# Gate/up products P4 and P3 built from quarter products, mask spread by DMA, mask pieces halved

**Profiler page.** The page is one execution under the profiler, slowest core; times in us unless marked ns, Lnnn a source line. Parts: engine busy times, 40 slices in busy tenths (PEclk is TensorE's granted clock), DMA queues, the critical chain, the costliest instruction groups (busy, mean ns, idle before and its releaser), DMA issues.

```text
span 3642.1 us, 40872 instructions; the slowest of 8 cores (3625.3 to 3642.1 us)
## 1 busy us (share of the span) xinstructions
PE 3549.4 (97%) x16560; PEld 1616.7 (44%) x16560; DVE 1772.5 (49%) x1330; ACT 309.8 (9%) x355; POOL 167.9 (5%) x339
## 2 busy tenths in 40 slices
PE   5999999999999999999999999999999999989998
PEld 3444444444444444444444444444444444434443
DVE  5544444444444444444333356665433444456565
ACT  4100000000000000000011100000000000001111
POOL 1000000000000000000000000000000000000000
PEclk9999999999999999999999999999999999999999
DMA  8687777777777777776665555556667887999997
GB/s 234 121 151 146 137 140 140 141 142 137 145 150 138 140 142 138 143 139 106 103 116 97 94 98 108 104 130 160 137 133 162 196 183 180 206 235 232 239 237 209
DMA packets 126281, 554.35 MB, mean 152 GB/s; under 512 B 12688, under 2 KB 34704, under 8 KB 96272
## 3 DMA queue, kind: packets, MB, share of 16 engines
q0 software_dynamic: 43200, 304.11, 51.9%
q1 hardware_dynamic: 81168, 225.09, 20.2%
q10 hardware_dynamic: 1728, 22.55, 1.9%
HBM read 774.51 MB, written 81.26 MB: 235 GB/s over the span
## 4 chain that ended last, share of the span: by engine, by line
PE 91%; DMA 7%; DVE 1%; issue 1%; ACT 0%; POOL 0%; SPq 0%; DVEq 0%; POOLq 0%; ACTq 0%
PE pr L455 91%; DMA wb<-wd 4%; DMA xs<-x 1%; DMA wb<-wm 1%; DVE wb L794 0%; DVE bns L705 0%; PE pr L448 0%; ACT xn L569 0%; DMA xrb<-xc 0%; ACT xop L579 0%; PE pr L492 0%; ACT du2a L695 0%; DVE du2a L1041 0%; DVE du2a L1037 0%; ACT d L597 0%
## 5 line engine op out<-in xcount | busy, mean ns | idle before, releaser
L455 PE MATMUL pr<-xop,wb 128*128 128x512 f16 x11456 | 2479.3, 379 | 8.0 <-DVE wb L794 4.3
L455 PEld LDWEIGHTS pr<-xop,wb 128*128 128x128 bf16 x11456 | 1121.1, 98 | 1363.0 <-issue 17.6
L455 PE MATMUL pr<-hop,wb 128*128 128x512 bf16 x4816 | 1046.0, 380 | 29.7 <-DMA wb<-wd 29.7
L455 PEld LDWEIGHTS pr<-hop,wb 128*128 128x128 bf16 x4816 | 471.6, 98 | 603.9 <-issue 40.8
L745 DVE TENSOR_TENSOR wb<-wb,wb 128x4096 bf16<-128x4096 bf16 (+2 forms) x296 | 654.3, 2211 | 46.7 <-DMA wb<-wd 27.3
L865 DVE TENSOR_TENSOR u<-pr,u 128x1024 f32<-128x1024 f32 x142 | 173.9, 1224 | 872.3 <-PE pr L455 872.1
L865 DVE TENSOR_TENSOR c<-pr,u 128x1024 f32<-128x1024 f32 x84 | 102.9, 1225 | 272.3 <-PE pr L455 272.3
L382 POOL DMA_DIRECT2D wb<-wgu x172 | 91.3, 531 | 1939.3 <-PE pr L455 1882.3
L794 DVE TENSOR_TENSOR wb<-wb,me 128x2048 bf16<-128x2048 bf16 x64 | 143.7, 2287 | 61.7 <-DMA wb<-wm 61.7
L597 ACT ACTIVATE slb<-u,sgcol 128x512 f32<-128x512 f32 x84 | 56.1, 715 | 1167.5 <-DVE u L865 1167.5
L831 DVE TENSOR_REDUCE red<-mkb 128x32 f32<-128x1024 int32 x128 | 149.6, 1210 | 0.0
(11 more groups left out here) (60 smaller groups left out, 518.6 us busy)
## 6 DMA issues: line engine op xcount, KB each, us to landing
wb<-wgu POOLq DMA_DIRECT2D x172, 1024.0 KB, 11.7
mkb<-mask SPq DMA_DIRECT2D x128, 512.0 KB, 8.6
wb<-wd POOLq DMA_DIRECT2D x64, 896.0 KB, 10.5
wb<-wm POOLq DMA_DIRECT2D x32, 1024.0 KB, 8.5
prb<-part SPq DMA_DIRECT2D x64, 512.0 KB, 14.3
wb<-wd POOLq DMA_DIRECT2D x32, 960.0 KB, 13.7
part<-d SPq DMA_DIRECT2D x48, 512.0 KB, 4.6
hT<-hx SPq DMA_DIRECT2D x43, 512.0 KB, 7.6
```

The source lines that it names most:

```text
L455: ins = te.matmul(ps[:, m * 512:(m + 1) * 512], w[:, (m * kt + k) * 128:(m * kt + k + 1) * 128], x[:, k * 512:(k + 1) * 512], start=(first ...
```

**Starting point.**

| | before |
|---|---|
| median of 3 runs | 3643.2 us (3642.31 to 3647.7) |
| the profiled execution's time | 3643.84 us |
| its span (slowest core; all cores 3625.3 to 3642.1) | 3642.1 us |
| PE busy | 3549.4 us, 97% |
| PEld (weight loads) busy | 1616.7 us, 44% |
| DVE busy | 1772.5 us, 49% |
| ACT / POOL busy | 309.8 us / 167.9 us |
| chain that ended last | PE 91%, DMA 7%, DVE 1% |
| granted TensorE clock, mean of the cores | 0.992 to 0.995 of full speed |

**Computes.**

```
xn = layernorm(x)                              # x: 8192 x 4096, f32
s  = xn @ (weight * block_mask).T              # 4096 x 4096, a 0/1 mask in 32 x 32 blocks
h  = silu((xn @ w_gate.T) * s_gate) * ((xn @ w_up.T) * s_up)    # int weights, 4096 -> 11008
g  = silu((h @ w_down.T) * s_down)             # 11008 -> 4096
out = x + s * g
```

**Patch.** In the 42 gate/up groups 1 to 42, P4 = A22 x T4 and P3 = S4 x B22 are each split once more by the same scheme. A quarter product has 8 matmuls of 128 x 256, and there are seven, so 56 matmuls stand for 32. VectorE makes four sums of weight quarters (128 x 1024) per product; the sums of the input quarters are made once, in group 1, partly in place, and what they overwrite is saved to memory and read back before the masked product. Quarter products lie in half banks of PSUM tensors 2 and 3; ScalarE copies the first to tq, and VectorE adds the others up (o_a to o_d). Gate/up groups 1 to 42 no longer alternate PSUM pairs: the other five products use tensors 0 and 1. There is one h buffer where there were two. The mask pieces are 128 x 512, two buffers, eight pieces per group in four visits of two. The reduced mask goes to memory as bytes and is spread over the partitions by four DMAs, and the multiplications with it use four instructions of 1024 columns where there were two of 2048.

```diff
+QUART = (("w11", "x11", 0), ("s2", "t2", 2), ("s3", "t3", 3), ("w12", "x21", 4), ("s1", "t1", 7),
+         ("s4", "x22", 5), ("w22", "t4", 6))
+Q1, Q6, Q7, Q2, Q5, Q3, Q4 = range(7)
...
+def pl_at(n, s, i):
+    return 12 * (n - 1) + 6 * s + i + 1
+def l_no(n, s):
+    return 2 * (n - 1) + s
...
-        hx = [at(f"hx{i}", AC + 24576 + 4096 * i, 2048, BF16) for i in range(2)]
-        mkb = [at(f"mkb{i}", AC + 32768 + 4096 * i, 1024, I32) for i in range(2)]
+        hx = at("hx", AC + 20480, 2048, BF16)
+        tq = at("tq", AC + 20480, 256, F32)
+        mkb = [at(f"mkb{i}", AC + 24576 + 2048 * i, 512, I32) for i in range(2)]
+        me = at("me", AC + 24576, 4096, U8)
+        lsa = at("lsa", AC + 28672, 1024, BF16)
+        lsb = at("lsb", AC + 30720, 1024, BF16)
...
+        ext = [at(f"ext{i}", AC + 32768 + 12288 * i, 6144, F16) for i in range(2)]
...
+        half_bank = lambda i: pr[2 + i // 4][:, (i % 4) * 256:(i % 4 + 1) * 256]
...
                 def mask_piece(i):
-                    t, c = i // 4, i % 4
+                    t, c = i // 8, i % 8
                     if i >= 2:
                         sy.wait_ge(v_rd, i - 1)
                     sy.dma_start(mkb[i % 2][:, :],
-                                 d_mask[t * 128:(t + 1) * 128, c * 1024:(c + 1) * 1024]
+                                 d_mask[t * 128:(t + 1) * 128, c * 512:(c + 1) * 512]
                                  ).then_inc(mk_ld[i % 2], 16)
...
                     if n <= 32:
-                        mask_piece(4 * (n - 1))
-                        mask_piece(4 * (n - 1) + 1)
+                        mask_piece(8 * (n - 1))
+                        mask_piece(8 * (n - 1) + 1)
                     h_store(n - 1)
                     if n <= 32:
-                        mask_piece(4 * (n - 1) + 2)
-                        mask_piece(4 * (n - 1) + 3)
-                    if n == 36:
-                        sy.dma_start(e32[:, :], d_e32).then_inc(e_ld, 16)
+                        for i in range(2, 8):
+                            mask_piece(8 * (n - 1) + i)
...
+                    if n == 34:
+                        sy.wait_ge(v_bm, 1)
+                        sy.dma_start(d_bm, bmt[:, :]).then_inc(bm_st, 16)
+                        sy.wait_ge(bm_st, 16)
+                        sy.wait_ge(v_rd, 256)
+                        for i in range(4):
+                            sy.dma_start(me[32 * i:32 * i + 32, :].rearrange("p (k c) -> p k c", c=128),
+                                         bass.AP(d_bm.tensor, i * 128, [[0, 32], [512, 32], [1, 128]])
+                                         ).then_inc(me_ld[i], 16)
...
+                def quarters(n, s):
+                    q, wr, xr = ((P4, "A22", "T4"), (P3, "S4", "B22"))[s]
+                    w, x, e = wslot(n, wr), xop[XSLOT[xr]], ext[s]
+                    k = l_no(n, s)
+                    wq = {"w11": w[:, 0:1024], "w12": w[:, 1024:2048], "s3": w[:, 2048:3072],
+                          "w22": w[:, 3072:4096], "s2": lsb[:, :], "s1": lsa[:, :],
+                          "s4": w[:, 0:1024]}
+                    xq = {"x11": (x, 0, 512), "t1": (x, 256, 512), "x21": (x, 4096, 512),
+                          "x22": (x, 4352, 512), "t2": (e, 0, 256), "t3": (e, 2048, 256),
+                          "t4": (e, 4096, 256)}
+                    for i, (a, b, o) in enumerate(QUART):
+                        if i == Q1:
+                            if k >= 1:
+                                te.wait_ge(a_q, k)
+                            else:
+                                te.wait_ge(a_12, 1)
+                        elif i == Q6:
+                            if k >= 1:
+                                te.wait_ge(v_o, 7 * (k - 1) + 4)
+                            te.wait_ge(v_l, 4 * k + 2)
+                            if n == 1:
+                                te.wait_ge(v_q, 4 * s + 3)
+                        elif i == Q7:
+                            if n == 1:
+                                te.wait_ge(v_q, 4 * s + 1)
+                        elif i == Q2:
+                            if k >= 1:
+                                te.wait_ge(v_o, 7 * (k - 1) + 6)
+                            else:
+                                te.wait_ge(v_hb, 1)
+                        elif i == Q5:
+                            te.wait_ge(v_l, 4 * k + 3)
+                            if k >= 1:
+                                if s:
+                                    te.wait_ge(v_21, n)
+                                else:
+                                    te.wait_ge(v_12, n - 1)
+                        elif i == Q3:
+                            te.wait_ge(v_l, 4 * k + 4)
+                        elif n == 1:
+                            te.wait_ge(v_q, 4 * s + 4)
+                        t, off, st = xq[b]
+                        for kk in range(8):
+                            ins = te.matmul(half_bank(o), wq[a][:, kk * 128:(kk + 1) * 128],
+                                            t[:, off + kk * st:off + kk * st + 256],
+                                            start=(kk == 0), stop=(kk == 7))
+                        if i < 6:
+                            ins.then_inc(pl, 1)
+                    ins.then_inc(pt, 1)
...
+                            elif n <= N_MK0:
+                                te.wait_ge(v_w, n - 1)
...
+                        if kd == "gu" and q in (P4, P3):
+                            quarters(n, int(q == P3))
+                            continue
...
-                        if q == P1 and 37 <= n <= 40:
-                            mask_expand(n - 37)
...
+                        for i in range(2):
+                            k = l_no(n, i)
+                            sc.wait_ge(pl, pl_at(n, i, Q1))
+                            if i == 0:
+                                sc.wait_ge(h_st, 16 * n)
+                            if k >= 1:
+                                sc.wait_ge(v_o, 7 * (k - 1) + 5)
+                            sc.copy(tq[:, :], half_bank(0)).then_inc(a_q, 1)
...
+                def mask_two(n, i):
+                    if n <= 32:
+                        mask_red(8 * (n - 1) + 2 * i)
+                        mask_red(8 * (n - 1) + 2 * i + 1)
+                def wl(n, s):
+                    return wslot(n, ("A22", "S4")[s])
+                def l_3(n, s):
+                    w = wl(n, s)
+                    if s == 0:
+                        ve.wait_ge(v_s1, n)
+                    else:
+                        ve.wait_ge(v_s4, n)
+                    ve.tensor_tensor(w[:, 2048:3072], w[:, 0:1024], w[:, 2048:3072], ALU.subtract
+                                     ).then_inc(v_l, 1)
+                def l_2(n, s):
+                    w, k = wl(n, s), l_no(n, s)
+                    ve.wait_ge(v_l, 4 * k + 1)
+                    if k >= 1:
+                        ve.wait_ge(pl, pl_at(n, s, Q6) - 6)
+                    ve.tensor_tensor(lsb[:, :], w[:, 3072:4096], w[:, 2048:3072], ALU.subtract
+                                     ).then_inc(v_l, 1)
+                def l_1(n, s):
+                    w, k = wl(n, s), l_no(n, s)
+                    ve.wait_ge(v_l, 4 * k + 2)
+                    if k >= 1:
+                        ve.wait_ge(pl, pl_at(n, s, Q5) - 6)
+                    ve.tensor_tensor(lsa[:, :], lsb[:, :], w[:, 0:1024], ALU.add).then_inc(v_l, 1)
+                def l_4(n, s):
+                    w, k = wl(n, s), l_no(n, s)
+                    ve.wait_ge(v_l, 4 * k + 3)
+                    ve.wait_ge(pl, pl_at(n, s, Q1))
+                    ve.tensor_tensor(w[:, 0:1024], w[:, 1024:2048], lsb[:, :], ALU.subtract
+                                     ).then_inc(v_l, 1)
...
+                def q_sets(s):
...
...
+                hb = lambda a, b: pr[2 + a // 4][:, (a % 4) * 256:(a % 4) * 256 + (b - a) * 256]
+                def r_of(n, s):
+                    return u2_of(n) if s else u3
+                def o_a(n, s):
+                    k, r = l_no(n, s), r_of(n, s)
+                    ve.wait_ge(a_q, k + 1)
+                    if s:
+                        ve.wait_ge(v_w, n)
+                    else:
+                        ve.wait_ge(v_22, n)
+                    ve.tensor_tensor(r[:, 0:256], r[:, 0:256], tq[:, :], ALU.add).then_inc(v_o, 1)
+                def o_b(n, s):
+                    k, r = l_no(n, s), r_of(n, s)
+                    ve.wait_ge(pl, pl_at(n, s, Q7))
+                    ve.wait_ge(v_o, 7 * k + 1)
+                    ve.tensor_tensor(tq[:, :], hb(2, 3), tq[:, :], ALU.add).then_inc(v_o, 1)
+                    ve.wait_ge(v_o, 7 * k + 2)
+                    ve.tensor_tensor(r[:, 256:512], r[:, 256:512], tq[:, :], ALU.add).then_inc(v_o, 1)
+                    ve.wait_ge(v_o, 7 * k + 3)
+                    ve.tensor_tensor(tq[:, :], hb(3, 4), tq[:, :], ALU.add).then_inc(v_o, 1)
+                    ve.wait_ge(v_o, 7 * k + 4)
```

(154 more changed lines are left out.)

89 lines of the change are left out of this document (31 added, 58 removed).

**Outcome.** New time over old: 1.0683, so slower.

| | before | after |
|---|---|---|
| median | 3643.66 us (3642.31 to 3647.7, 4 runs) | 3905.66 us (3893.86 to 4251.69, 4 runs) |
| ratio | | 1.0683, 95% interval 1.0634 to 1.0733 |
| span of the profiled core | 3642.1 us | 3892.3 us |
| mean granted TensorE clock of the cores | 0.992 to 0.995 | 0.967 to 0.975 |

Executions in which the cores of one die showed a lower clock than the others (here the 4251.69 us, 0.85 on four cores) are in no ratio and in no comparison of this document. The change made the kernel 6.8% slower. The forecast was slower, at 3715 us with a range up to 3820; the time lies above the range.

The account below looks back on a forecast made before the run. TensorE was taken to bound the gate/up stage, with no idle between matmuls. 3643 - 72 (quarter products) - 2 (mask spread) + 144 (refill waits) + about 2 (input quarters) gave 3715 us, range 3580 to 3820.

Parts of the forecast that it names:

- What bounds the kernel: Gate/up stage: TensorE is the bound, one group every 48.35 us for 224 matmuls of 512 columns, no idle between.
- the weight loads do hide: Quarter products on TensorE: a weight load does not outlast 256 columns, so half of 215.9 ns a matmul should hold.
- some 10 us of new work a group on VectorE: Gate/up groups: eight weight quarters and the smaller adds bring some 10 us to VectorE, which was half idle.
- The wait for refills: Mask visits in gate/up groups: three refills stand in a row ahead of adds TensorE waits for; sixteen packets an engine, about 14 us.
- Its price: Last mask visit 2 to 8 us past the fifth product's end; 4.5 us on 32 groups, +144 us.
- The gain of the quarters: Two of seven products in 42 groups: 6.05 us instead of 6.91, 0.86 us off each of 84, some 72 us.
- VectorE's chain just keep up: Weight quarter sums in gate/up groups: VectorE's last sum lands some 0.3 us before TensorE wants it.
- The input quarters: Making the sums of input quarters at the start adds about 2 us.
- Spreading the mask by DMA: Mask spread, formerly done by TensorE: about 2 us saved.
- The strongest way to the other side: Smaller mask pieces land in about 6 us, visits hide under matmuls, only the gain is left: about 3575 us; faster 0.30.

**Why the direction was right and the time was not.**

**The main cause of the slowdown.** In the 32 groups that work on the mask, VectorE reduces the mask in four visits over two buffers. A refill of a buffer takes some 9 to 13 us when weight loads run, VectorE waits for it, and TensorE waits for the add or the quarter sum that stands behind the visit in VectorE's order (on the slowest core 139.7 us for the u3 add, the one that reads P7, and 49.2 us for the last weight sum of P4). With the mask's loads taken away and all reduces kept on VectorE, a group fell from 56.11 to 47.84 us and the kernel from 1.068 to 0.997 of the one before (95% interval 0.993 to 1.001). Over the 32 groups that is 265 us, more than the 250 us by which the whole kernel had become longer.

**What bounds the kernel, right.** The prediction took TensorE as the bound, with no idle time in a 48.35 us group. A quarter product of eight 256-column matmuls took 0.874 us start to start, 109 ns a matmul, so the weight loads do hide, as it had argued from eight 128-column matmuls issued within 0.61 us. It put some 10 us of new work a group on VectorE; in the groups with mask work VectorE was busy 35.1 us a group, against 23.3 us in the kernel before with its mask pieces halved, so 11.8 us more.

**The wait for refills, right in kind and place.** The prediction said that three refills stand in a row, that the pieces keep 128 packets each and take turns with weight packets, and that a pair beside weights needs about 14 us. The pieces issued behind one first visit landed in 12.1 and 13.3 us, those behind the next visit in 11.2 and 12.2, and one issued when no weights moved in 2.6 us. Halving the pieces in the kernel before brought 128 more of them and 18432 more packets, 144 each, so the packets of a piece did not get fewer. The Trainium skill, "DMA: Bandwidth & Descriptors", section on queues, rings and completion order, says that a DMA engine takes turns between the queues it has work for, packet by packet; the landing times agree with that.

**Its price, wrong: this is the step that failed.** The prediction put 4.5 us on each of 32 groups, from a span of 2 to 8 us. The excess over the version without loads was 8.3 us a group: 6.4 us of TensorE idle and 1.9 us of matmuls at a lower clock. The term was 144 us and measured 265. Two things were missed. First, the idle time alone, 6.4 us, lies in the upper part of that span, where its own 14 us for a pair of pieces pointed: in the group at 647 us, two such refills in a row would end the third visit at about 677 us (an estimate from the row times), 7 us behind the end of the fifth product at 669.8; it ended at 675.0, and TensorE stood still for 6.59 us:

```profile
674.32 0.69 DVE L923 TENSOR_REDUCE red<-mkb 128x16 f32<-128x512 int32 x1 [2.15 <-DMA mkb<-mask]
...
676.39 1.86 PE L566 MATMUL pr<-xop,wb 128*128 128x256 f16 x8 [6.59 <-DVE u L1058]
```

Second, the prediction left the clock out: it put nothing on the matmuls that follow a wait. In the group before, after a wait of 6.43 us, the granted clock was 0.52, about the 1.2 GHz level, and three quarter products took 4.94 us where three take 2.62. The Trainium skill, "TensorE: Matmul & The Clock Gate", section on the HAM clock gate, says that an idle array falls back to the half-rate clock and returns to the full one only under load; the trace agrees, with 0.52 for the 5 us behind that wait and 1.00 after them.

**The gain of the quarters, too large.** The prediction took 72 us for 84 products, 1.72 us a group. Groups with quarters and no mask work went from 48.35 to 47.76 us, 0.59 us a group, some 25 us in all. A 256-column matmul takes slightly more than half of a 512-column one (109.2 ns, where half of 215.9 is 108.0), and in nearly every group TensorE waits for a weight sum of the second set, lsa. The prediction had VectorE's chain just keep up, its last sum some 0.3 us before TensorE wants it; this sum comes late. The timeline of the kernel after, in a group without mask work:

```profile
2013.18 0.69 DVE L1034 TENSOR_TENSOR u<-pr,u 128x512 f32<-128x512 f32 x1
...
2013.79 0.41 DVE L1035 TENSOR_TENSOR u<-pr,u 128x256 f32<-128x256 f32 x1
2014.12 0.68 DVE L968 TENSOR_TENSOR lsa<-lsb,wb 128x1024 bf16<-128x1024 bf16 x1
...
2015.06 1.03 PE L566 MATMUL pr<-xop,lsa 128*128 128x256 f16 x8 [0.65 <-DVE lsa L968]
```

The sum stands behind the adds for the first set. It costs about 0.8 to 0.9 us a group, from one quarter's start to the next: here 1.69 us (2013.37 to 2015.06) instead of 0.87. Together with the slower matmul (112 of them, 0.14 us) that is most of the 1.13 us by which the gain fell short. This error points the same way as that of the wait, so the two add up: 121 us from the wait and 47 us from the gain, of the 179 to 198 us by which the time lay above the forecast. The direction was not luck: the wait that decided it had been foreseen, only too small.

**Small terms.** The input quarters were put at 2 us. They are made in the first of the 32 groups, which without the mask's loads took 48.66 us against 47.76, 0.9 us more. The stretch ahead of it came out at 133.7, 134.9 and 136.8 us in three kernels that have the same start, so the 4.0 us by which it was shorter than before are partly chance. Spreading the mask by DMA saved the 0.44 us that each of four groups had spent on it. The last gate/up group and the first masked one together took 107.7 us instead of 101.1, where four mask multiplications of 4.63 us share VectorE with the quarter sums: TensorE stood still for 7.55 us behind one of them. That was not in the sum. Some 6 us more in the masked and down products stay unexplained.

**The strongest way to the other side, not met.** It was that the smaller pieces land in 6 us and the gain is left (about 3575 us; its own terms give 3571). The median over all pieces was indeed 6.4 us (8.6 us before), and it was 6.4 us as well in the kernel before with nothing but its pieces halved, which lost no time that could be told from chance. The median hides what counts: in the two groups between 600 and 690 us, the pieces for which a second or third visit waited and whose issue is in view had taken 8.7 to 13.3 us.

**What to carry to other kernels.**

When work is moved into more and smaller visits over the same number of buffers, price each refill at its own place in the period, by what else the DMA does then; the median landing time says nothing of it. Then ask what stands behind the visit in its engine's order and how soon the bounding engine needs that: halved pieces and four visits cost TensorE less than 10 us of waiting in the old schedule and some 205 us in the one where VectorE has quarter sums to make and quarter products follow close. Look at more than one core: the same lateness showed as a wait for one instruction on some cores and for a later one on others. And when the bounding engine is TensorE, a wait of several us can cost more than itself: behind one of 6.43 us the next matmuls ran at the lower clock, which over the 32 groups made matmuls 59.4 us longer beside 205.5 us of waiting.

**What the runs showed of the hardware.**

- A 256 KB load of 128 rows landed in 2.6 us with no weight loads in flight and in 11.2 to 13.3 us beside them, not far from the 13.6 to 15.2 us that 512 KB pieces took in the kernel before behind the second visit of a group. The bytes mattered less than the company.
- After an idle stretch of 6.4 us TensorE's granted clock was 0.52 for 5 us; 256-column matmuls then came some 206 ns apart (24 in 4.94 us), against 109 ns.
- At the full clock, 256-column matmuls with a new weight load each ran 109.2 ns apart, 512-column ones 215.9 ns apart.
